# Where the dense blocks of a four-layer graph network run: a different number of them beside the isolated blocks

## The diff under test

Three more dense blocks come ahead of the isolated ones, and six are mixed in among them, one after every fourth or fifth. The run beside the aggregation gets 15 places in place of 22. The run beside the third level keeps 74; the run beside the second level is the remainder.

```diff
-DENSE_FIRST = 46
-DENSE_MIXED = 0
-BESIDE_D, BESIDE_G = 74, 22
+DENSE_FIRST = 49
+DENSE_MIXED = 6
+BESIDE_D, BESIDE_G = 74, 15
```

## What the kernel has to compute

```python
x = _layernorm(x + _L0_gnn_ref(x, edge_index, ...))          # MLP 64-128-64, then normalised sum over edges
x = _layernorm(x + _L1_gnn_ref(x, edge_index, edge_weight, ...))  # two weighted convolutions
x = _layernorm(x + _L2_gnn_ref(x, src, dst, ...))            # attention, softmax over the edges of a destination
x = _layernorm(x + _L3_gnn_ref(x, src, dst, edge_attr_32, ...))   # edge MLP, sum, update MLP

def _L0_gnn_ref(node_features, edge_index, W1, b1, W2, b2):
    h = jax.nn.relu(node_features @ W1 + b1) @ W2
    ...
    msgs = h[src] * norm[:, None]
    return jax.ops.segment_sum(msgs, dst, num_segments=n) + b2
```

## The kernel as it stood

| what | value |
|---|---|
| time, median of 3 runs | 3104.68 us (3100.06 to 3104.74) |
| the profiled execution: its time, its span | 3107.48 us, 3105.7 us |
| PE busy | 2250.3 us (72%) |
| DVE busy | 1993.7 us (64%) |
| ACT busy | 1393.1 us (45%) |
| POOL busy | 2164.9 us (70%) |
| mean granted PE clock | 0.845 |
| opening run, isolated blocks | 0 to about 686 us, 686 to about 1128 us |
| level without units, second level | to about 1490 us, to about 1868 us |
| third level, scores, aggregation | to about 2205 us, 2240 us, 2460 us |
| messages | to the end |

### Its profile

One profiled execution on the slowest core, in us unless ns is written; L12 is line 12 of the kernel. 1 busy time (PEld: TensorE's weight loads), 2 busy tenths in 40 slices (PEclk: granted clock), 3 DMA queues, 4 the chain that ended last, 5 costly groups with the idle time before them and its releaser, 6 DMA issues.

```text
span 3105.7 us, 39571 instructions
## 1 busy us (share of the span) xinstructions
PE 2250.3 (72%) x10732; PEld 1226.8 (40%) x10732; DVE 1993.7 (64%) x3955; ACT 1393.1 (45%) x2555; POOL 2164.9 (70%) x1658
## 2 busy tenths in 40 slices
PE   2778999938777736666688877999476476666665
PEld 1334444424444424544344443444244333333332
DVE  5445688838777746666599995777699543333332
ACT  2666677725444312222355555777343132322232
POOL 7777877778677138888688737888222478888887
PEclk9889999968888857788799988999787587777777
DMA  6997422223555445565345433444366522222221
GB/s 194 287 299 199 94 56 56 56 45 80 121 119 121 97 98 128 131 135 125 80 101 124 108 95 81 103 105 104 77 146 162 130 63 58 54 55 55 55 55 25
DMA packets 619894, 331.63 MB, mean 107 GB/s; under 512 B 535780, under 2 KB 580960, under 8 KB 619677
## 3 DMA queue, kind: packets, MB, share of 16 engines
q1 hardware_dynamic: 546077, 282.42, 35.8%
q0 software_dynamic: 73600, 46.68, 8.8%
HBM read 197.17 MB, written 130.70 MB: 106 GB/s over the span
## 4 chain that ended last, share of the span: by engine, by line
POOL 41%; issue 17%; PE 16%; DVE 13%; DMA 7%; SPq 4%; ACT 1%; DVEq 0%; ACTq 0%; POOLq 0%
POOL g_row L820 26%; POOL x_with_info L827 8%; POOL out_rows L827 7%; DMA x_with_info<-wide 4%; PE pair L1001 3%; PE bank L1021 3%; DVE rT L1639 2%; PE bank L930 2%; DVE ss L1562 2%; DMA l_b<-t_x 1%; PE bank L1055 1%; PE pair L1012 1%; SPq L698 1%; DVE x_r L1616 1%; PE pair L930 1%
## 5 line engine op out<-in xcount | busy, mean ns | idle before, releaser
L820 POOL DMA_INDIRECT g_row<-t_x,gidx x600 | 806.4, 1344 | 339.4 <-issue 181.1
L1238 ACT ACTIVATE hid<-pair,b_up 128x1000 f32<-128x1000 f32 x375 | 406.4, 1084 | 69.5 <-PE pair L1002 68.7
L1022 PE MATMUL bank<-hid,w_dn 128*64 128x500 f32 x750 | 414.0, 635 | 0.0
L1021 PE MATMUL bank<-hid,w_dn 128*64 128x500 f32 x750 | 414.0, 635 | 0.0
L1001 PE MATMUL pair<-xT,w_top 64*128 64x500 f32 x550 | 332.1, 686 | 18.4 <-ACT hid L1238 17.4
L820 POOL DMA_INDIRECT g_row<-x_with_info,src_i x200 | 273.0, 1365 | 95.7 <-issue 54.6
L1002 PE MATMUL pair<-xT,w_bot 64*128 64x500 f32 x550 | 332.6, 687 | 0.0
L820 POOL DMA_INDIRECT g_row<-in_x,dst_i x200 | 265.3, 1327 | 91.1 <-issue 64.6
L820 POOL DMA_INDIRECT g_row<-t_h,gidx x200 | 260.9, 1304 | 93.0 <-issue 76.5
L827 POOL DMA_INDIRECT out_rows<-n_r,fidx x200 | 250.1, 1250 | 64.9 <-issue 60.0
L827 POOL DMA_INDIRECT x_with_info<-info_r,sidx x200 | 241.8, 1209 | 60.9 <-issue 60.9
(11 more groups left out here) (258 smaller groups left out, 5248.4 us busy)
## 6 DMA issues: line engine op xcount, KB each, us to landing
x_in<-in_x_cols SPq DMA_DIRECT2D x100, 250.0 KB
x_with_info<-wide SPq DMA_DIRECT2D x50, 476.0 KB
wide<-in_x SPq DMA_DIRECT2D x50, 448.0 KB
out_rows<-x_r SPq DMA_DIRECT2D x100, 224.0 KB
l_k<-keep_row SPq DMA_DIRECT2D x150, 125.0 KB
l_a<-t_x SPq DMA_DIRECT2D x150, 112.0 KB
l_k<-on_row SPq DMA_DIRECT2D x50, 250.0 KB
t_x<-x_r SPq DMA_DIRECT2D x100, 112.0 KB
```

The source lines that it names most:

```text
L820: return g.indirect_dma_start(out=to, out_offset=None, in_=table, in_offset=bass.IndirectOffsetOnAxis(ap=index[:, tile:tile + 1], axis=0), ...
L1021: T.matmul(run.down[0:D, 0:CH], w_dn[a.stage][:, 0:D], hid[a.b2][:, 0, :], start=True, stop=True)
L1022: T.matmul(run.down[D:128, 0:CH], w_dn[a.stage][:, 0:D], hid[a.b2][:, 1, :], start=True, stop=True)\
L1238: A.activation(hid[a.b2][:, :, :], run.up[a.b2][:, :, 0:CH], ACT.Relu, bias=b_up[:, a.stage:a.stage + 1]).then_inc(Cn["hid"], 1)
```

## A guess before measuring

It took PE and DVE to pace the isolated blocks, POOL's gathers to floor the second level, loads and stores to pace the aggregation; 0 + 52 - 33 - 5 = +14 us, lowered to +11, gave 3115 us, likely 3090 to 3136.

## On the chip

The kernel needs nearly the same time, 0.37% less.

The changed kernel takes 3093.01 us (median of 6 runs, 3086.47 to 3095.61) against 3104.71 us before: a ratio of 0.9963, interval 0.9945 to 0.9982, so 6 to 17 us faster. The profiled execution is its fastest (3086.47 us, span 3084.7) and the one of before took 3107.48 us (span 3105.7). The two traces therefore differ by 21.0 us, more than the medians do; what follows divides those 21 us.

What follows compares the result with a forecast made beforehand.

Steps and rivals of the forecast that it cites:

- Nine units in the opening run are free: Opening stretch: nine added units, about 31 us, fit into PE's idle 47 of 70 us, so 0 us.
- Fifteen units among the isolated blocks cost 52 us, by the period of one block: Isolated blocks' stage: a block takes 15.0 us with two units, 19.5 with three; at 3.5 us a unit, +52 us.
- The second level gives 33 us, down to a floor near 345 us set by POOL's gathers: Second level's stage: seventeen fewer units would free 49 us of DVE, but POOL's 200 gathers do not shrink: -33 us.
- The aggregation gives 5 us: Aggregation: its loads and stores set the pace, so seven units less give perhaps -5 us.
- The count of units: Units by stage: opening 154 to 163, isolated 62 to 77, second level 63 to 46, aggregation 22 to 15, third level 74.
- the sum of +14: Whole kernel: the stage terms 0 + 52 - 33 - 5 = +14 us, taken down a little to +11.
- a case for the other side: Isolated stage and second level: added units fill PE's idle quarter at 2.3 us each, second level falls 40 us: 3094 us.

## Review

### Why the prediction was wrong

The prediction was 3115 us, 10 us slower; measured were 3093.0 us, 12 us faster (ratio 0.9963, 0.9945 to 0.9982). The main cause of the gain is that the stage of the second level's gathers is shorter by 37 us (378.3 to 341.4) with 17 units less, while the isolated blocks' stage, where 15 units were added, grew by only 26 us (469.6 to 496.1). The prediction had the first nearly right and the second at twice its size, because it took that stage's tail as unchanged. Point by point:

- **Nine units in the opening run are free: right.** PE idled 47 of 70 us there; after the change it idles 20, and its first product on gathered rows starts at 677.6 us in place of 677.0. Moving these nine units alone gave 3081.7 us, 26 us less than the kernel before, and is the whole of the gain and more.
- **Fifteen units among the isolated blocks cost 52 us, by the period of one block: wrong, the stage grew by 26.5 us.** This is the step that failed. The price a unit was near: the steady part grew by 45.2 us for the fourteen units that fell in it, 3.2 us each in place of the 3.5 taken. But the sum was steady price times units, with the stage's tail left out of it, and the tail fell from 66.2 to 50.1 us although it took the fifteenth unit. In the kernel before, SyncE asked for a dense block's columns seven places ahead; in the tail, where a step has two units, the request had to wait for a dense block that had not run yet, and the stores that DVE waited for stood behind it in the same queue. Each round took 14.1 us. Asking five places ahead alone, with no block moved, cut the stage by 20.6 us (469.6 to 449.0) and the tail by 20.5, and gave 3086.8 us against 3107.4 us. With dense blocks mixed in, the dense blocks of the tail lie further apart: SyncE's waits for such a block there fell from 33.9 to 16.3 us, DVE's waits for those stores from 18.3 us to none, and the tail is 50 us with either look-ahead. Mixing thus removed by accident a wait that one constant removes better. The Trainium skill, "PSUM — Partial Sum Buffer", section "Engine vs sequencer instructions", states strict first-in first-out queues for ScalarE, VectorE and GpSimdE. SyncE's queue kept its order in this trace too: nothing was issued in the 7.9 us before the waiting load, and the stores behind it followed 0.4 us after it.
- **The second level gives 33 us, down to a floor near 345 us set by POOL's gathers: right**, 36.9 us and 341.4 us. The sum let a unit give 2.9 us there, so that some eleven of the seventeen would reach the floor. In the runs it took thirteen: the level took 378.3 us with 69 units, 352.2 with 60, 340.7 with 56 and 341.4 with 52. The last four gave nothing.
- **The aggregation gives 5 us: too small.** It gave 10.6 us, 1.5 us a unit (with nine units the stage took 211.6 to 214.8 us in three traces and 221.0 in a fourth, with sixteen 222.5 to 227.9); shortening that run alone gave 11.4 us there, but the second level, which took the seven units, grew by 13.0 us and the kernel took 3116.3 us against 3107.4 us. Which wait sets this stage stays open. DVE's busy time in it fell from 193.7 to 171.9 us, twice what the stage gave back, while DVE's waits for POOL's line 894 grew from 23.3 to 35.1 us.
- **The count of units was off without harm.** It had 63 to 46 units in the second level and 22 to 15 in the aggregation; the program has 69 to 52 and 16 to 9, since the last places are partly empty. The differences, which the sum used, were the same.

With the isolated stage and the aggregation as measured, the sum of +14 becomes 14 - 25.5 (isolated) - 3.9 (second level) - 5.6 (aggregation) = -21 us, the difference of the two profiled spans (what the other stages differ by, -3.0, +0.7, +2.4 and -0.1 us, cancels); the medians put it at 12 us. Of the 25.5 us, 16.1 are the tail, 2.6 the stage's head, and some 7 the price of a unit.

The prediction also named a case for the other side, 3094 us: units at 2.3 us each in PE's idle quarter, and 40 us from the second level. Its time was met within 1 us, but by luck: the units cost 3.2 us each in the steady part, and the tail, which that case took as unchanged too, more than made up for it.

The change also was not what made the time. Its first part alone is 11 us faster than all of it (3081.7 against 3093.0 us). Made one at a time, its three parts gave -26, -6 and +9 us, -23 in sum against -12 together. The second level accounts for the gap: its stage fell by 26.1 us with nine units gone to the opening run and by 34.6 us with fifteen gone to the isolated blocks, and rose by 13.0 us with seven more, which is -47.7 in sum, but with all three it fell by 36.9 us, down to its floor. With the first part, the shorter look-ahead and four units more beside the third level the kernel took 3054.1 us, 1.8% less than before.

### What to carry to other kernels

The price of a unit read from a stage's steady period says nothing of its head and tail: read the chain of waits in the tail too, and ask what a reordering does to it. A look-ahead counted in places is safe only while it is shorter than the stretch that its buffers cover. Where steps hold fewer units that stretch shrinks (here to six places for three buffers, under a look-ahead of seven), the request waits for work not yet done, and it holds whatever stands behind it in its queue. And take such a change apart: alone, one of its three constants gave more than all of the gain (3081.7 us), one nearly nothing (3101.7 us), and one cost time (3116.3 us, all against 3107.4 us).

### What the runs showed that was not expected

The stage of the second level's gathers has a sharp knee: between 76 and 56 units each costs 1.9 to 2.9 us (391.3 us with 76, 378.3 with 69, 352.2 with 60, 340.7 with 56), and below 56 nothing clear of the 3 us between traces, with 20.5 us between POOL's last gather and its next. The third level, with PE already busy 308 of 337 us at a granted clock of 0.97, took four more units for 3.8 us, no more than its traces with equal units differ by. The opening run has room for nine units but not for eighteen: with eighteen, PE reached the first aggregation product 17.6 us later (719.8 against 702.2 us), as much as five or six units mixed in among the isolated blocks would have cost.
